# h, y and h2 turned by 32x32 block transposes on VectorE and a swap through DRAM, h in place of x, and the second turn reordered

## The edit

h, y and h2 no longer pass TensorE, except in the turns that are written out at the start (h of items 0 to 2, y of 0 to 2, h2 of 0) and h2 of item 15. VectorE transposes the 32x32 blocks within the 128x512 elements; SyncE stores the result to DRAM in four transfers of 64 KB and loads it back in one of 256 KB, with the blocks in their new places; ScalarE copies the high part and GpSimd subtracts for the low part. The six buffers for this are slots 0 to 5 of `stage`, which holds arriving weights until the start-up is over, so VectorE waits for the splitting of the weights before it writes them. h is written over x in one tile of four places, the loop has four turns per pass, and the orders of the engines in turn 1 and in the loop are changed.

```diff
-LOOP = (1, 7)
+QUAD = 32
+QUADS = P // QUAD
+LOOP = (0, 3)
...
-        x_sb = sb("x_sb", [P, 2, TPB, D])
+        hx = sb("hx", [P, 4, TPB, D])
         x_again = sb("x_again", [P, TPB, D])
-        h_sb = sb("h_sb", [P, 2, TPB, D])
...
+        h_blk, h_feat, h2_blk, h2_feat, y_blk, y_feat = (stage[:, k, :] for k in range(6))
...
+        def by_feature(part):
+
+            return part[:, :, :].rearrange("p f (t q j) -> p (f t) q j", t=TPB, q=QUADS)
+
+        def as_landed(feat):
+
+            return feat.rearrange("p (q a j) -> p a q j", q=QUADS, j=QUAD)
...
+            def put(blk, dram, done):
+
+                for q in range(QUADS):
+                    sp.dma_start(dram[:, :, q, :].rearrange("g i e -> i g e"),
+                                 blk[q * QUAD:(q + 1) * QUAD, :].rearrange("i (g e) -> i g e", g=QUADS)).then_inc(done, 16)
+
+            def get(feat, dram, done):
+                sp.dma_start(feat, dram.rearrange("g i q e -> (g i) (q e)")).then_inc(done, 16)
...
-            def step(B, more=3):
+            def step(B, more=4):
 
                 b = B[0]
-                if more > 2:
-                    load_x(nxt(B, 3))
-                sp.wait_ge(h2_done, TPB * b)
+                put_h2(b - 1)
                 load_rows2(b)
+                get_h2(b - 1)
+                if more > 1:
+                    put_h(b + 2)
+                    if more > 2:
+                        load_rows1(b + 3)
+                    get_h(b + 2)
                 store(nxt(B, -2))
                 load_gb(b - 1)
                 if more:
+                    put_y(b + 1)
+                    get_y(b + 1)
                     sp.wait_ge(x1_ready, b + 1)
...
+            def low_back(parts, feat, hi_ready, lo_ready, b):
+
+                hi, lo = (by_feature(part) for part in parts)
+                pool.wait_ge(hi_ready, b + 1)
+                pool.tensor_tensor(lo, as_landed(feat), hi.bitcast(F32), ALU.subtract).then_inc(lo_ready, 1)
...
                 low(s_step(b, 1), 1)
+                h2T_lo_back(b - 1)
                 low(s_step(b, 2), 2)
+                if more:
+                    hT_lo_back(b + 2)
                 low(s_step(b, 3), 3)
                 low(g_step(b - 1, 0), 0)
                 low(g_step(b - 1, 1), 1)
+                if attn:
+                    yT_lo_back(b + 1)
                 low(g_step(b - 1, 2), 2)
...
+            def high_back(part, feat, hi_ready):
+
+                se.activation(by_feature(part), as_landed(feat), ACT.Copy).then_inc(hi_ready, 1)
...
                 high(s_step(b, 1), 1)
+                h2T_hi_back(b - 1)
                 if attn:
                     ww_hi_part(N)
                 tanh_s(b, 2)
                 high(s_step(b, 2), 2)
+                if more:
+                    hT_hi_back(b + 2)
                 tanh_s(b, 3)
...
+                tanh_g(b - 1, 2)
                 if attn:
-                    yT_hi_part(N)
-                tanh_g(b - 1, 2)
+                    yT_hi_back(b + 1)
                 high(g_step(b - 1, 2), 2)
                 tanh_g(b - 1, 3)
-                if more:
-                    hT_hi_part(nxt(B, 2))
                 high(g_step(b - 1, 3), 3)
...
+            def blocks(blk, src, ready):
+
+                ve.transpose(blk.rearrange("p (g f t j) -> p t f g j", g=QUADS, f=KD, t=TPB),
+                             src.rearrange("p t (f g i) -> p t f g i", f=KD, g=QUADS)).then_inc(ready, 1)
...
                 if attn:
-                    hT_lo_part(N)
                     rms_prep(N)
                 gated_s(b, 0)
                 ln2_h(b - 1)
+                h2_to_blocks(b - 1)
                 if more:
                     ln1_stats(nxt(B, 2))
-                h2T_lo_part(b - 1)
+                    ln1_h(nxt(B, 2))
                 if attn:
                     qk_args(N)
+                if more:
+                    h_to_blocks(nxt(B, 2))
                 gated_s(b, 1)
...
                 if attn:
                     y_part(N)
+                    y_to_blocks(b + 1)
                 gated_g(b - 1, 1)
                 x1_part(B, acc_o)
-                if more:
-                    ln1_h(nxt(B, 2))
-                if attn:
-                    yT_lo_part(N)
...
                 if attn:
                     Q(M, 0, 1, s_step(b, 0))
-                N(b - 1)
-                if attn:
                     Q(M, 1, 0, s_step(b, 0) + 1)
...
                 O(b, 3)
-                if attn:
-                    Y(M)
                 G(b - 1, 2)
                 Dn(b - 1, 0)
                 G(b - 1, 3)
-                if more:
-                    A(nxt(B, 2))
                 Dn(b - 1, 1)
...
+            A(at(2))
             b = 1
             S(b, 0, None)
-            S(b, 1, None)
-            A(at(2))
-            S(b, 2, None)
+            Q(at(2), 0, 1, s_step(b, 0))
+            Q(at(2), 1, 0, s_step(b, 0) + 1)
+            S(b, 1, TPB * 2 + 1)
+            N(0)
+            S(b, 2, TPB * 2 + 2)
             O(b, 0)
-            Q(at(2), 0, 1, s_step(b, 1) + 1)
-            N(0)
-            Q(at(2), 1, 0, s_step(b, 2) + 1)
-            S(b, 3, TPB * 2 + 1)
+            T(at(2))
+            S(b, 3, None)
...
```

More of the change, by code:

```diff
@@ L57, in nxt, with at @@
 def nxt(B, k=1):
[L59 to L64, removed]
+    b, half, par, quarter, slot = B
+    return b + k, half + (par + k) // 2, (par + k) % 2, quarter + (slot + k) // 4, (slot + k) % 4
+def at(b, i=0):
+    return 4 * i + b, 2 * i + b // 2, b % 2, i + b // 4, b % 4
 def later(b):
@@ L84, in adaln_kernel @@
     out_bat = out_dram.rearrange("b (p t) d -> b p t d", p=P)
+    h_dram, h2_dram, y_dram = (nc.dram_tensor(name, (QUADS, QUAD, QUADS, P), F32).ap()
+                               for name in ("h_blocks_dram", "h2_blocks_dram", "y_blocks_dram"))
     with ExitStack() as ctx:
@@ L169, in adaln_kernel @@
         wgate_loaded = sem("wgate_loaded")
-        x_loaded = [sem(f"x_loaded{k}") for k in range(2)]
+        x_loaded = [sem(f"x_loaded{k}") for k in range(4)]
         xa_loaded = sem("xa_loaded")
@@ L177, in adaln_kernel @@
         out_stored = [sem(f"out_stored{k}") for k in range(2)]
+        h_put, h2_put, y_put = sem("h_put"), sem("h2_put"), sem("y_put")
+        h_got, h2_got, y_got = sem("h_got"), sem("h2_got"), sem("y_got")
         cst_made = sem("cst_made")
@@ L204, in adaln_kernel @@
         h_done = sem("h_done")
+        h_blocks = sem("h_blocks")
+        h2_blocks = sem("h2_blocks")
+        y_blocks = sem("y_blocks")
         hsq_ready = sem("hsq_ready")
@@ L326, in load_x @@
             def load_x(B):
-                sp.dma_start(x_sb[:, B[2], :, :], x_bat[B[0]]).then_inc(x_loaded[B[2]], 16)
+                sp.dma_start(hx[:, B[4], :, :], x_bat[B[0]]).then_inc(x_loaded[B[4]], 16)
             def load_x_again(b):
@@ L354, in store, with put_h, get_h, put_h2 @@
                 sp.dma_start(out_bat[B[0]], x1[:, B[2], :, :]).then_inc(out_stored[B[2]], 16)
-            def step(B, more=3):
+            def put(blk, dram, done):
[4 more added lines that the diff above has]
+                sp.dma_start(feat, dram.rearrange("g i q e -> (g i) (q e)")).then_inc(done, 16)
+            def put_h(b):
+                sp.wait_ge(h_blocks, b - 2)
+                put(h_blk, h_dram, h_put)
+            def get_h(b):
+                sp.wait_ge(h_put, 16 * QUADS * (b - 2))
+                get(h_feat, h_dram, h_got)
+            def put_h2(b):
+                sp.wait_ge(h2_blocks, b)
+                put(h2_blk, h2_dram, h2_put)
+            def get_h2(b):
+                sp.wait_ge(h2_put, 16 * QUADS * b)
+                get(h2_feat, h2_dram, h2_got)
+            def put_y(b):
+                sp.wait_ge(y_blocks, b - 2)
+                put(y_blk, y_dram, y_put)
+            def get_y(b):
+                sp.wait_ge(y_put, 16 * QUADS * (b - 2))
+                get(y_feat, y_dram, y_got)
+            def mixer_rows(b):
+                load_ga_x1(b)
+                load_x_again(b)
+            def step(B, more=4):
                 b = B[0]
-                if more > 2:
-                    load_x(nxt(B, 3))
-                sp.wait_ge(h2_done, TPB * b)
+                put_h2(b - 1)
                 load_rows2(b)
+                get_h2(b - 1)
[4 more added lines that the diff above has]
+                    get_h(b + 2)
                 store(nxt(B, -2))
@@ L365, in step @@
                 if more:
+                    put_y(b + 1)
+                    get_y(b + 1)
                     sp.wait_ge(x1_ready, b + 1)
[L367 to L371, removed]
+                    mixer_rows(b + 1)
+                    if more > 3:
+                        load_x(nxt(B, 4))
             def chunks(*cs):
@@ L419, in _ @@
             chunks(19, 20, 21, 22, 23)
[L420 to L423, removed]
             sp.wait_ge(h_done, TPB * 3)
             load_rows1(3)
+            sp.wait_ge(x1_ready, 1)
+            mixer_rows(1)
```

(175 more changed lines are left out.)

11 lines of the change are left out of this document (4 added, 7 removed).

## The program it belongs to

```python
h = _layernorm(x) * (1 + ca) + sa
# mixer
qkv = _rms(h) @ w_qkv.T
q, k, v = split(qkv); q = _rms(q); k = _rms(k); w = exp(k)
y = sigmoid(q) * (cumsum(w * v) / (cumsum(w) + 1e-06))
u, g = split(y @ w_swiglu.T)
x = x + ga * (h + u * silu(g) @ w_out.T)
# feed-forward
h2 = _layernorm(x) * (1 + cb) + sb
x = x + gb * ((silu(h2 @ w_gate.T) * (h2 @ w_up.T)) @ w_down.T)
```

## Baseline

| | before |
|---|---|
| time, median of 3 | 677.19 us |
| profiled execution, its own time | 676.73 us |
| its span | 674.8 us |
| mean granted TensorE clock | 0.997 |
| TensorE busy | 658.5 us, 98% |
| VectorE busy | 509.0 us, 75% |
| ScalarE busy | 298.6 us, 44% |
| GpSimd busy | 264.8 us, 39% |
| DMA, mean of the span | 50 GB/s |

### Profiler output for the unedited kernel

How to read it: one execution, slowest core, us unless ns; L and a number is a source line. 1 busy time by engine, 2 the same in 40 slices (tenths; PEclk the granted TensorE clock), 3 DMA queues, 4 the chain that set the end, 5 groups by cost and what they waited for, 6 DMA issues and landing times.

```text
span 674.8 us, 14397 instructions
## 1 busy us (share of the span) xinstructions
PE 658.5 (98%) x5259; PEld 637.2 (94%) x5259; DVE 509.0 (75%) x927; ACT 298.6 (44%) x678; POOL 264.8 (39%) x227
## 2 busy tenths in 40 slices
PE   8989969999999999999999999999999999999997
PEld 6688969999999999999999999999999999999997
DVE  6889786877877787887868788787778778676464
ACT  5755535353443536345253533535344353533222
POOL 5695643243333424343333433334343332432322
PEclk9999989999999999999999999999999999999999
DMA  8453021100201101011110202110020110001000
GB/s 322 137 141 118 1 56 40 51 22 24 71 23 54 39 27 43 23 59 34 54 36 8 66 23 54 39 54 20 19 70 23 39 39 23 17 24 40 24 19 22
DMA packets 20570, 33.75 MB, mean 50 GB/s; under 512 B 2449, under 2 KB 6801, under 8 KB 20545
## 3 DMA queue, kind: packets, MB, share of 16 engines
q1 hardware_dynamic: 20544, 33.42, 16.0%
HBM read 29.11 MB, written 4.29 MB: 50 GB/s over the span
## 4 chain that ended last, share of the span: by engine, by line
PE 85%; DVE 9%; issue 2%; POOL 2%; ACT 2%; DVEq 0%; POOLq 0%; ACTq 0%
PE bank L1274 16%; PE bank L1275 16%; PE bank L1276 16%; PE bank L1299 8%; PE bank L1300 8%; PE bank L1301 8%; PE bank L1377 3%; PE bank L1379 3%; PE bank L1378 3%; PE bank L1357 3%; DVE act L879 1%; DVE act L883 1%; DVE den L1014 1%; POOL a_lo L459 1%; PE bank L1483 1%
## 5 line engine op out<-in xcount | busy, mean ns | idle before, releaser
L459 POOL TENSOR_TENSOR a_lo<-act,a_hi 128x512 fp32r<-128x512 f32 x127 | 174.9, 1377 | 356.3 <-ACT a_hi L603 356.3
L603 ACT ACTIVATE a_hi<-act 128x512 fp32r<-128x512 f32 x127 | 80.3, 633 | 239.2 <-DVE act L883 239.2
L1274 PE MATMUL bank<-yT_hi,w_hi 128*128 128x256 f32 x512 | 144.4, 282 | 3.6 <-DVE yT_lo L1028 3.6
L1274 PE MATMUL bank<-h2T_hi,w_hi 128*128 128x256 f32 x512 | 143.9, 281 | 0.0
L1275 PE MATMUL bank<-yT_lo,w_hi 128*128 128x256 f32 x512 | 143.7, 281 | 0.0
L1276 PE MATMUL bank<-yT_hi,w_lo 128*128 128x256 f32 x512 | 143.4, 280 | 0.0
L1275 PE MATMUL bank<-h2T_lo,w_hi 128*128 128x256 f32 x512 | 143.3, 280 | 0.0
L1276 PE MATMUL bank<-h2T_hi,w_lo 128*128 128x256 f32 x512 | 143.1, 279 | 0.0
L1299 PE MATMUL bank<-w_hi,a_hi 128*128 128x256 f32 x496 | 140.6, 283 | 1.6 <-POOL a_lo L459 1.1
L1300 PE MATMUL bank<-w_lo,a_hi 128*128 128x256 f32 x496 | 139.5, 281 | 0.0
L1301 PE MATMUL bank<-w_hi,a_lo 128*128 128x256 f32 x496 | 139.2, 281 | 0.0
(11 more groups left out here) (129 smaller groups left out, 1047.0 us busy)
## 6 DMA issues: line engine op xcount, KB each, us to landing
rows<-mod_rows SPq DMA_DIRECT2D x30, 256.0 KB, 3.4
stage<-weights SPq DMA_DIRECT2D x27, 256.0 KB, 5.1
x_sb<-x SPq DMA_DIRECT2D x16, 256.0 KB, 3.7
x_again<-x SPq DMA_DIRECT2D x16, 256.0 KB, 3.4
out<-x SPq DMA_DIRECT2D x15, 256.0 KB, 2.1
ga_x<-mod_rows SPq DMA_DIRECT2D x16, 128.0 KB, 3.2
gb_out<-mod_rows SPq DMA_DIRECT2D x16, 128.0 KB, 3.4
x<-wmod SPq DMA_DIRECT2D x2, 512.0 KB, 3.7
```

The source lines that it names most:

```text
L459: pool.tensor_tensor(a_lo[:, s, :], act[:, s % NACT, :], a_hi[:, s, :].bitcast(F32), ALU.subtract).then_inc(alo_ready, 1)
L603: se.activation(a_hi[:, s, :], act[:, s % NACT, :], ACT.Copy).then_inc(ahi_ready, 1)
L1274: pe.matmul(out, w_hi[:, c:c + P], hi, start=k == 0, stop=False)
```

## Expected

TensorE was taken to bound the kernel; 40 groups of 0.43 us removed give 17.2 us off 677.2 us, with the second turn counted as zero and added work off TensorE. Predicted 660 us, range 656 to 668.

## Measured

New time over old: 0.9929, so faster.

The kernel after takes 672.29 us, the median of five runs (670.72 to 674.29), against 676.93 us before: a ratio of 0.9929, with a 95% interval of 0.9918 to 0.9940. It is faster by 4.6 us, where 17 us was forecast.

What follows compares the result with a forecast made beforehand.

Steps and rivals of the forecast that it cites:

- TensorE bounds the kernel, and 40 groups of four matmuls give 17.2 us: Looped turns: TensorE runs without a gap; removing 13 groups for h, 14 for h2, 13 for y saves 0.43 us each.
- VectorE and GpSimd don't become the bound: Each turn: VectorE (75% busy) swaps three subtractions for three transposes of 0.7 to 1 us; GpSimd (39%) gains three subtractions.
- y arrives in time by DRAM: Looped turns: y's new route takes some 9 us, against 12.7 us until its next matmul, about 0.9 us sooner after the change.
- The slower outcome: Stores and load take 12 us instead of 5.5, y overruns about 3 us in 13 turns: 699 us; chance of slower 0.11.
- All that is taken out reaches the end: Whole kernel: the 17.2 us of removed TensorE groups lie all on the path that sets the end.
- The rewritten second turn counts as zero, give or take 3 us: Start-up: the second turn may win or lose 2 to 3 us, as TensorE idled 6 us between 80 and 160 us.
- The forecast gave h as much room as y: Route through DRAM: h2 and h have as much room as y or more.

## Looking back

### Why the prediction was wrong

The main cause is that TensorE's loop grew from two turns per pass to four. With TensorE's loop put back to two turns per pass, and nothing else changed, the kernel after takes 663.37 us instead of 672.29 us; with the loop of four turns alone put into the kernel before, that one rises from 676.82 to 682.84 us, and 5.2 us of the rise are in the two turns with a jump. Of the 8.9 us between 672.29 and 663.37 about 6 are seen in the traces at the two jumps back. The second cause is the reordered second turn. With both put back and all but one of the 40 block transposes kept, the time is 659.55 us, where 660 was forecast for the change.

- **TensorE bounds the kernel, and 40 groups of four matmuls give 17.2 us.** Right. A looped turn fell from 39.85 to 38.56 us, 1.29 us for three groups, 0.43 us each as read from starts in the timeline. The mean length of such a matmul, 0.27 us, would have given 1.1 us a group and a far too large sum.
- **VectorE and GpSimd don't become the bound.** Right for the looped turns; for the second turn see below. The three block transposes take 0.70 to 0.71 us each, at the low end of the estimate of 0.7 to 1 us. GpSimd's new subtractions take 1.3 to 1.4 us. VectorE rises from 75% to 80% of the span and GpSimd from 39% to 48%, without a wait of TensorE in the ordinary turns.
- **y arrives in time by DRAM.** Right. In the turn before the first jump back, y was split 8.6 us after it was written, where some 9 us were estimated, with 3 us to spare. Two pieces of the estimate missed and nearly made up for each other: from the first store's issue to the load's took 3.2 us instead of 2.1, and from there to ScalarE's copy 2.7 instead of 3.4. The slower outcome was looked for here, in late transfers, and that was the wrong place.
- **All that is taken out reaches the end.** This step failed. It listed what each turn loses and gains, and left out that the loop's length changes too. At each of its two jumps back TensorE stood for 2.3 and 3.1 us with no engine or transfer to wait for, and the two turns with a jump took 6.1 us too much together. From 160 to 560 us, 32 packets of code were fetched where the loop of two turns had one. That the holes are the fetching itself is inferred from the two coming and going together, in the kernel after and in the kernel before alike. A turn is 314 matmuls, each with a weight load, 628 instructions by the program's text; two turns are 1,256 and four are 2,512. The Trainium skill, "Runtime: NRT & Kernel Launch", section "Instruction fetch mechanics", gives TensorE's instruction memory as 2,048 instructions, refilled in blocks of 256, and says that a taken branch whose target isn't in the current window of two pages forces a fetch before execution goes on. By the size of the memory two turns fit and four don't, and both traces agree: one packet and no hole with 1,304 instructions in the loop before, 32 packets and a hole per jump after. By a window of two such blocks, 512 instructions, the loop of two turns would have had to fetch at each jump back as well; here the measurement decides, and it showed no hole and one packet.
- **The rewritten second turn counts as zero, give or take 3 us.** This term was mis-sized: the new turn costs 4.3 to 5.5 us. The stretch from the first cumulative-sum product of item 1 to that of item 3 took 83.7 us in the kernel after and 82.6 us with TensorE's loop of two turns; with the old order of that turn it took 78.2 us, with either loop. Most of it are waits of TensorE on VectorE, 10.9 us between 40 and 125 us in the kernel after and 7.5 with the old order. The 1.1 us between 83.7 and 82.6 go with the clock: in the kernel after the mean granted clock was 0.91 from 40 to 60 and again from 80 to 100 us, so parts of both stretches ran at the lower of the two levels, 1.2 and 2.4 GHz, and TensorE had stood for 3.2 of the first 20 us. The others show 0.91 in one such stretch only, so the second fall isn't shown to be due to the order. The prediction read TensorE's 6 idle us between 80 and 160 us as room to win or lose 2 to 3 us and counted nothing for it; in that turn VectorE was the one that was late. In time the old order alone brought 3.0 us (669.33 us) with the four-turn loop and 3.8 us with TensorE's loop of two turns (from 663.37 to 659.55 us).
- **A smaller piece of the second turn.** The first load of h from DRAM waited for the split of all the weights, since it lands in one of their buffers, and ScalarE stood for 5.6 us. Freed from all but its own buffer's weights, with TensorE's loop of two turns, the kernel took 661.83 instead of 663.37 us. The intervals overlap, so the size is open; in the trace the wait is gone, and the stretch between items 1 and 3 fell from 82.55 to 80.01 us, 2.5 of the 4.3 us above. The forecast gave h as much room as y; this one load in the start-up had none, as it waited for the weights.

What stays open: where between two and four turns the holes begin, how much each engine's new order bears of what the second turn costs beyond the late load, and what brings the clock down in one execution and not in the next. None of this was tried.

### What to carry to other kernels

Before changing how many turns a loop holds, count the instructions per pass of the busiest engine, and look at the packets of code inside the loop; each engine may have a loop of its own length, as long as its semaphores count alike. Where the bound engine has no gaps, read the price of an instruction from the distance of starts. A new order of a start-up turn is a change of its own and deserves its own sum, for the engine that is late there.

### What the runs showed of the hardware

A hole at a jump back costs more in some executions than the time that TensorE stands. In the kernel after the holes were 2.3 and 3.1 us, the granted clock stayed at 1.00 behind them, and the two turns were 2.6 and 3.5 us too long. With the second turn in its old order a hole of 3.06 us was followed by a mean granted clock of 0.72 from 412 to 418 us, and the turn was 4.9 us too long; with the first load of h freed from the last weights a hole of 2.45 us was followed by 0.57 from 256 to 260 us, and the turn was 4.3 us too long. The runs of the three kernels with the new route and these jumps spread over 3.6 to 4.2 us, those with the new route and a two-turn loop over 1.5 to 2.1 us, but the kernel before with the jumps over 1.2 us only, and the kernel before itself over 0.9 us on one chip and 2.7 us on another. The changing clock may be behind the spread; only one execution of each was profiled. Where code was being fetched, the profile named once "issue" and once VectorE as what the hole waited for, so the name is no guide; the code packets are. The block transpose of 128x512 float32 elements took 0.71 us on VectorE, as long as a subtraction of the same size (0.69 us), though it reads and writes in pieces of 32 elements.
